# Dealing the softmax row maxima of four head groups as one sequence over the expert mixture and the attention

### Which function is being tuned?

```python
xn = layernorm(x)                                  # x: 1 x 1024 x 256
# attention: Qf, Kf are 16 heads of 16 numbers, scaled per head
scores = einsum('bhqd,bhkd->bhqk', Qf, Kf) / sqrt(16)
scores = where(causal, scores, -inf)
att = einsum('bhqk,bhkd->bhqd', softmax(scores), V) @ W_proj.T
# mixture: 8 experts, cw holds the weights of the top two per token
a = silu(einsum('td,edf->tef', xn, gate_w)) * einsum('td,edf->tef', xn, up_w)
y = einsum('ted,te->td', einsum('tef,efd->ted', a, down_w), cw) * 4
out = x + att + y
```

### Which lines change?

The 160 pieces of the four groups become one sequence, dealt over the mixture's units 3 to 15 and the attention's units of groups 0 to 2 (the last three of group 2 excepted), in proportion to a number given for each unit (`room`): 4200 for a mixture unit, and in the attention 6 per query column plus 420, less 1600 or 1000 where VectorE also normalises or turns back an output. The cost of a piece is its columns plus 112 per masked and 64 per unmasked head. A share that would run over a group's end is cut there, so that joining and turning happen wherever a group's last piece falls. The instructions themselves stay as they are.

Worked out from the two versions' lists (pieces, and their score columns per head):

| where | pieces before | pieces after | columns before | columns after |
|---|---|---|---|---|
| mixture | 53 | 66 | 24,064 | 30,208 |
| attention group 0 | 40 | 38 | 18,432 | 17,408 |
| attention group 1 | 40 | 35 | 18,432 | 15,872 |
| attention group 2 | 27 | 21 | 12,800 | 10,240 |

A mixture unit that had 3 to 5 pieces now has 4 to 6. Group 0's join moves from mixture unit 12 to unit 10, group 1's from unit 8 of attention group 0 to unit 4, group 2's from unit 8 of group 1 to unit 7, and group 3's stays at unit 8 of group 2.

```diff
--- before.py
+++ after.py
@@ -138,32 +138,67 @@
     return [items[n * k // 3:n * (k + 1) // 3] for k in range(3)]
 
 
-MAX_COST = [64 + len(u[5]) * u[3] for u in MAXU]
-
-
 MIX_FIRST = 3
 TAIL = 3
-MIX_MAX = [range(0)] * MIX_FIRST + spread(MAX_COST, [1] * (len(MIXU) - TAIL - MIX_FIRST))
-ATT_SLOTS = [u[3] + 128 for u in ATTU]
-ATT_MAX = spread(MAX_COST, ATT_SLOTS[-TAIL:] + ATT_SLOTS[:-TAIL])
+
+
+def max_cost(unit):
+
+    qt, k0, wc, w, piece, heads = unit
+    return len(heads) * (w + (112 if k0 + w == (qt + 1) * P else 64))
+
+
+def room(g, i):
+
+    if g < 0:
+        return 4200 if i >= MIX_FIRST else 0
+    if g == G - 2 and i >= NATT - TAIL or g > G - 2:
+        return 0
+    n = g * NATT + i
+    other = 1600 if n >= 2 and (n - 2) % NATT in HALF_ENDS else 1000 if n >= 4 and (n - 4) % NATT in HALF_ENDS else 0
+    return max(6 * ATTU[i][3] + 420 - other, 0)
+
+
+def shares():
+
+
+    out = spread([max_cost(u) for u in MAXU] * G,
+                 [room(-1, i) for i in range(len(MIXU))] + [room(g, i) for g in range(G - 1) for i in range(NATT)])
+    for s in range(len(out) - 1):
+        edge = out[s].start // len(MAXU) * len(MAXU) + len(MAXU)
+        if out[s].stop > edge:
+            out[s], out[s + 1] = range(out[s].start, edge), range(edge, out[s + 1].stop)
+    return out
+
+
+SHARES = shares()
+
+
+def share(g, i):
+
+    s = i if g < 0 else len(MIXU) + g * NATT + i
+    return SHARES[s] if 0 <= s < len(SHARES) else range(0)
 
 
 def slot_maxima(g, i):
 
-    n = NATT if g >= 0 else len(MIXU)
-    if i < n - TAIL:
-        of, k = g + 1, ATT_MAX[TAIL + i] if g >= 0 else MIX_MAX[i]
-    else:
-        of, k = g + 2, ATT_MAX[i - (n - TAIL)]
-    return [(of, j) for j in k] if of < G else []
+    return [divmod(k, len(MAXU)) for k in share(g, i)]
+
+
+def joins(g, i):
+
+    k = share(g, i)
+    return k.stop // len(MAXU) - 1 if len(k) and k.stop % len(MAXU) == 0 else None
 
 
 def turns(g, i):
 
-    return g + 1 < G and i == (NATT if g >= 0 else len(MIXU)) - TAIL - 1
-
-
-IN_MIXTURE = NMAX + ATT_MAX[TAIL - 1].stop
+    if g < 0:
+        return joins(g, i - 1)
+    return joins(g, i - 1) if i else joins(-1, len(MIXU) - 1) if g == 0 else joins(g - 1, NATT - 1)
+
+
+IN_MIXTURE = share(-1, len(MIXU) - 1).stop + sum(turns(-1, f) is not None for f in range(len(MIXU)))
 
 
 def max_banks():
@@ -861,8 +896,8 @@
             for f in range(len(MIXU)):
                 parts = thirds(slot_maxima(-1, f))
                 mix_gate(f)
-                if f and turns(-1, f - 1):
-                    split_max(0)
+                if turns(-1, f) is not None:
+                    split_max(turns(-1, f))
                 for gi in parts[0]:
                     row_max(*gi)
                 if f >= 1:
@@ -874,8 +909,8 @@
                     mix_high(f)
                 for gi in parts[2]:
                     row_max(*gi)
-                if turns(-1, f):
-                    join_max(0)
+                if joins(-1, f) is not None:
+                    join_max(joins(-1, f))
             def add_mixture(b):
 
                 r = xs[:, 2 * b:2 * b + 2, :].rearrange("p t c -> p (t c)")
@@ -955,8 +990,8 @@
                 for i in range(NATT):
                     maxima = slot_maxima(g, i)
                     n = g * NATT + i
-                    if i and turns(g, i - 1):
-                        split_max(g + 1)
+                    if turns(g, i) is not None:
+                        split_max(turns(g, i))
                     if n >= 2 and (n - 2) % NATT in HALF_ENDS:
                         normalise(half_of(n - 2), maxima)
                     else:
@@ -964,8 +999,8 @@
                             row_max(*gi)
                     if n >= 4 and (n - 4) % NATT in HALF_ENDS and half_of(n - 4) < 2 * G - 2:
                         turn_back(half_of(n - 4))
-                    if turns(g, i):
-                        join_max(g + 1)
+                    if joins(g, i) is not None:
+                        join_max(joins(g, i))
                     if g == G - 2 and i >= NATT - 2:
                         for b in (2 * (i - NATT + 2), 2 * (i - NATT + 2) + 1):
                             add_mixture(b)
@@ -1080,8 +1115,8 @@
                 parts = thirds(slot_maxima(-1, f))
                 pe.wait_ge(ew_lo, e + 1)
                 gate_or_up(f, GATEB, 0, gate_used, gate_mm)
-                if f and turns(-1, f - 1):
-                    turn_max(0)
+                if turns(-1, f) is not None:
+                    turn_max(turns(-1, f))
                 if f == 1:
                     pe.wait_ge(prep_lo, lows(len(PREP) - 1))
                     pe.wait_ge(prep_hi, len(PREP))
@@ -1155,12 +1190,12 @@
                 pe.wait_ge(row_in[g], 16 * ROW_DMAS)
                 for i in range(NATT):
                     todo = slot_maxima(g, i)
-                    turning = i > 0 and turns(g, i - 1)
+                    turning = turns(g, i)
                     for e in range(len(ENTRY_HEADS[i])):
                         scores(g, i, e)
-                        if turning and e == 1:
-                            turn_max(g + 1)
-                        if todo and (e or not turning):
+                        if turning is not None and e == 1:
+                            turn_max(turning)
+                        if todo and (e or turning is None):
                             row_scores(*todo.pop(0))
                     for gi in todo:
                         row_scores(*gi)
```

### What does the profiler show before the change?

The page is one execution under the profiler, slowest core; times in us unless marked ns, Lnnn a source line. Parts: engine busy times, 40 slices in busy tenths (PEclk is TensorE's granted clock), DMA queues, the critical chain, the costliest instruction groups (busy, mean ns, idle before and its releaser), DMA issues.

```text
span 251.8 us, 4029 instructions
## 1 busy us (share of the span) xinstructions
PE 234.6 (93%) x1359; PEld 157.1 (62%) x1359; DVE 174.9 (69%) x515; ACT 117.4 (47%) x239; POOL 122.7 (49%) x173
## 2 busy tenths in 40 slices
PE   7769999989899999999899999999999999999981
PEld 2359876778787878788755555545554453666541
DVE  2995764467777686887679998899988995116033
ACT  2147853320202213000366757567675678785830
POOL 8268972967686984844332600546005370263100
PEclk9979999999999999999999999999999999999997
DMA  6922049969750499510000002950000000001102
GB/s 202 405 85 105 3 78 231 268 134 129 129 168 1 95 146 138 124 47 0 3 1 0 0 8 27 150 82 1 7 3 0 0 3 7 0 3 49 35 3 85
DMA packets 6990, 18.59 MB, mean 74 GB/s; under 512 B 1708, under 2 KB 2220, under 8 KB 6068
## 3 DMA queue, kind: packets, MB, share of 16 engines
q1 hardware_dynamic: 6376, 17.60, 31.4%
q10 hardware_dynamic: 592, 0.71, 0.9%
HBM read 10.77 MB, written 1.08 MB: 47 GB/s over the span
## 4 chain that ended last, share of the span: by engine, by line
PE 40%; DVE 18%; POOL 16%; DMA 7%; issue 7%; ACT 5%; SPq 5%; DVEq 0%; ACTq 0%; POOLq 0%
PE banks L1128 12%; PE banks L1111 10%; PE banks L1039 6%; DMA cwb<-cw_scratch 5%; DVE banks L837 5%; POOL act_t L477 4%; DVE mx L832 4%; PE banks L1061 3%; ACT prob L637 3%; PE banks L1147 3%; SPq L329 3%; POOL gate_up_lo L460 3%; PE banks L1021 2%; DMA xs<-in_x 2%; PE banks L1073 2%
## 5 line engine op out<-in xcount | busy, mean ns | idle before, releaser
L637 ACT ACTIVATE prob<-banks 128x512 f32<-128x512 f32 (+2 forms) x160 | 76.9, 560 | 31.1 <-PE banks L1111 30.8
L1039 PE MATMUL banks<-k_stack,q_stack 128*128 128x512 f32 (+3 forms) x192 | 62.6, 358 | 3.3 <-DVE mx L837 1.9
L837 DVE CUSTOM_DVE_ANT_0 banks<-banks,mask_w 128x128 f32<-128x128 f32 (+3 forms) x128 | 59.4, 512 | 2.0 <-PE banks L1039 1.5
L499 POOL TENSOR_SCALAR_AFFINE_SELECT prob<-prob 128x256 f32<-128x256 f32 x64 | 25.3, 406 | 71.6 <-ACT prob L637 70.9
L1111 PE MATMUL banks<-q_stack,k_stack 128*128 128x512 f32 (+2 forms) x160 | 58.5, 404 | 0.0
L1111 PEld LDWEIGHTS banks<-q_stack,k_stack 128*128 128x128 f32 x160 | 28.6, 188 | 31.2 <-ACT prob L637 22.5
L832 DVE TENSOR_REDUCE mx<-banks 128x1 f32<-128x512 f32 x64 | 41.5, 682 | 5.0 <-PE banks L1039 4.9
L1039 PEld LDWEIGHTS banks<-k_stack,q_stack 128*128 128x128 f32 x192 | 34.7, 188 | 14.1 <-DVE mx L837 6.8
L1128 PE MATMUL banks<-prob,v_aug 128*32 128x512 f32 (+3 forms) x384 | 40.9, 497 | 1.5 <-ACT prob L637 1.1
L615 ACT ACTIVATE act_t<-banks 128x512 f32<-128x512 f32 x16 | 9.6, 598 | 48.6 <-PE banks L1061 48.4
L482 POOL TENSOR_TENSOR act_lo<-act_t,act_hi 128x512 fp32r<-128x512 f32 x15 | 19.3, 1287 | 21.3 <-DVE act_hi L820 21.3
(11 more groups left out here) (151 smaller groups left out, 334.6 us busy)
## 6 DMA issues: line engine op xcount, KB each, us to landing
cwb<-cw_scratch SPq DMA_DIRECT2D x16, 256.0 KB, 5.0
eraw<-in_w_exp SPq DMA_DIRECT2D x4, 768.0 KB, 7.2
q_stack<-qT_hi SPq DMA_DIRECT2D x16, 128.0 KB, 4.7
k_stack<-kT_hi SPq DMA_DIRECT2D x16, 128.0 KB, 4.8
xs<-in_x SPq DMA_DIRECT2D x1, 1024.0 KB, 4.8
q_stack<-qT_lo SPq DMA_DIRECT2D x8, 128.0 KB, 4.8
k_stack<-kT_lo SPq DMA_DIRECT2D x8, 128.0 KB, 6.5
xs<-in_x SPq DMA_DIRECT2D x3, 256.0 KB, 4.7
```

The lines of the kernel that those rows point to most:

```text
L499: pool.affine_select(out=part, in_=part, compare_op=ALU.is_ge, fill=0.0, base=0, pattern=[[0, 2], [1, P]], channel_multiplier=-1).then_inc ...
L637: nc.scalar.activation(prob[n % 3][:, heads[0]:heads[-1] + 1, 0:w], STB[s % 4][:, 0:len(heads) * w].rearrange("p (h q) -> p h q", h=len(he ...
L837: ins = nc.vector.tensor_tensor_reduce(src, src, mask_w[:, HALF - w:HALF], 1.0, MASKED, ALU.add, ALU.max, mx[g % 2][:, piece, slot(hh), qt ...
L1039: ins = nc.tensor.matmul(max_bank(g, i)[:, j * wc:(j + 1) * wc], qst[g % 3][:, slot(hh), qt * P:(qt + 1) * P], kst[g % 3][:, hh // 2, k0:k ...
```

### What were the times without the change?

| | |
|---|---|
| median of 3 runs | 253.9 us (252.93 to 254.34) |
| the profiled execution | 253.56 us, span 251.8 us |
| TensorE busy | 234.6 us (93%) |
| VectorE busy | 174.9 us (69%) |
| ScalarE busy | 117.4 us (47%) |
| GpSimd busy | 122.7 us (49%) |
| first and last gate or up product of the mixture start at | 36.6 and 118.1 us |
| last join of maxima (group 3) starts at | 207.9 us |

### What did the forecast say?

The prediction took VectorE's in-order list to set the pace in both stages: +4.7 us in the mixture and -6.2 us in the attention sum to -1.5 us, giving 252.4 us, range 249.2 to 256.0.

### What happened to the run time?

Run time went up by 2.6%.

The kernel after the change takes 259.83 us (median of 6 runs, 259.2 to 262.63) against 253.7 us before (median of 6, 252.93 to 254.34): a ratio of 1.0259, with a 95% interval of 1.0221 to 1.0297. It is slower by 6.1 us, where 1.5 us less were forecast.

What follows compares the result with a forecast made beforehand.

Steps and rivals of the forecast that it cites:

- 1.5 us less: Whole kernel: the sum of +4.7 us in the mixture and -6.2 us in the attention; chance of faster 0.48.
- 4.7 us more: Mixture: 7.7 us of added VectorE work, less about 3 us taken back by its waits for GpSimd.
- 6.2 us less: Attention: of 7.7 us gained by removing VectorE's pieces, 6.2 us kept because TensorE is close behind.
- The loop through VectorE in the mixture: Mixture: next gate product waits behind row scores for a bank VectorE must free; added maxima lengthen this loop.
- VectorE's wait for the tanh: Mixture: about 1.1 us idle per unit, 13.5 us in 12 units; added maxima do not fill it.
- What the mixture absorbs: Mixture: only VectorE's waits for GpSimd, 4.0 us at most, absorb added work; 3 of 7.7 us assumed.
- What paces the attention: Attention: VectorE, busy 11.93 and 12.05 of 13 us, sets the pace; removal pays nearly in full, 7.7 us.
- TensorE as close behind: Attention: TensorE is busy 12.54 to 12.79 of 13 us by modelled ends, so only 6.2 us is kept.
- The dealing: Mixture and attention: dealing the pieces evenly by room was counted as nothing.
- The other side: Mixture takes all 7.7 us, TensorE holds the attention's gain at 4.5 us: 257.1 us; chance of slower 0.28.
- the 4.5 us allowed there: Attention, in the strongest way to a loss: TensorE's own work holds the gain at 4.5 us.

### Why was the prediction wrong?

**The main cause.** The mixture took in 13 more pieces of row maxima, 7.8 us of VectorE's work, and absorbed next to none of it, while the attention, relieved of 7.0 us of VectorE's work, became only 1.8 us shorter (85.54 to 83.70 us); 4.7 us more and 6.2 us less were forecast. With the move alone, the maxima left in the attention dealt by query width, the mixture was 8.7 us longer (92.31 against 83.57) and the attention 2.7 us shorter (82.80 against 85.54), and the kernel took 259.51 us. That is most of the measured 6.1 us. With the kernel after changed only in how the unit with the turn is dealt, the mixture was still 7.3 us longer (90.86) and the kernel took 259.2 us. Dealing the pieces by room adds 0.9 us in the attention (83.70 against 82.80) in the profiles.

**The loop through VectorE in the mixture.** The prediction said that a piece added to a mixture unit lengthens the unit, and does not fill VectorE's wait for the tanh. That held: the wait was 1.2 us a unit (15.4 us in 13 waits) where it had been 1.1 (13.5 in 12). That VectorE alone sets the pace there did not hold: with half of every reduction left out of the kernel before, the mixture lost 11.8 us of VectorE's work and became 2.7 us shorter.

**What the mixture absorbs.** The prediction let VectorE's waits for GpSimd, 4.0 us, take back 3 of the 7.7 us. This step failed. They fell by 1.2 us, and VectorE's waits for TensorE rose in their place: from 0.2 to 3.1 us in the profile of the kernel after, and to 1.2 us when the unit with the turn was dealt otherwise. In that last run VectorE's waits summed to 17.6 us, against 17.7 before, and the mixture was 7.3 us longer, with 7.8 us more of VectorE's work. TensorE makes the scores of each added piece as well, and at 79.67 of 83.57 us it had little room by its rows; the prediction counted no time for it. Halving the reductions in both kernels left 5.2 us of what the added pieces cost, 7.3 to 8.7 us at full width.

**The turn.** The prediction did not look at where the turn of group 0, TensorE's transpose of the group's joined maxima, lands. It moved from a mixture unit with five pieces to one with six, and a third of six is two. The second piece needs the bank that holds the turned maxima, and TensorE, with the up product behind it, stood 1.21 us until VectorE had split them. After that its granted clock read 0.50 in a stretch of 2 us, the lower of its two levels, 1.2 GHz, where the unit with one piece ahead of the up product kept 1.00. But stops of 2.00 us in the same profile, and of 1.62 us at the turn with halved reductions, left the clock at 1.00, so what made it fall stays open. The Trainium skill's page "TensorE: Matmul & The Clock Gate" (section "What's actually happening") has an idle array set back to 1.2 GHz. The trace agrees in the level, and in that the fall came after a stop. The unit took 8.96 us against 7.36, and dealing it otherwise took 1.45 us off the mixture in the profiles; in the timed runs 259.2 us against 259.83, which the intervals do not tell apart. One timed run of the kernel after, at a mean clock of 0.998, cannot have had the low clock in this unit, and at 259.2 us it was still 5.5 us slower than the kernel before. So the turn is not the main cause.

**What paces the attention.** The prediction read VectorE's 12 of 13 busy us as the pace, and kept 6.2 of the 7.7 us that went away. This step failed too, and by more: 1.8 us came back. VectorE's waits there grew from 9.3 to 14.2 us. With half of every reduction left out of the kernel before, VectorE lost 21.5 us of work in the attention, and the attention 4.4 us: some 0.2 us for each us. With half of the row scores left out it lost 2.3 us. So neither engine alone is the pace; a busy share of 89% (75.81 of 85.54 us) hid that TensorE was fuller, 83.34 us. The prediction named TensorE as close behind and yet took off only 1.5 us for it. Relieving VectorE gave more than relieving TensorE, 4.4 against 2.3 us, but for 5% of the stage's time its busy share fell from 89% to 67% (54.36 of 81.12 us), so this share does not measure how much comes back. The Trainium skill's page "Perfetto Trace Analysis" (section "Identifying the Most-Contended Engine") would have the engine with the highest occupancy optimized first, and judges TensorE not by its matmul time but by other measures, its weight loads among them. These are at 54% here (45.84 of 85.54 us), so by this rule VectorE comes first; the runs agree in the order of the two gains, and their size is what the measurement decides.

**The dealing.** The prediction counted the dealing by room as nothing. With 107 pieces in the attention and the mixture as before, it made the attention 4.5 us longer (90.01 against 85.54) and the kernel 258.47 us. It loads units of 512 queries with up to 2,688 columns, where the kernel before gave at most 2,048, and leaves most units of 128 queries empty. VectorE's waits for row scores grew from 6.2 to 7.9 us, and 1.7 us of waits for GpSimd came on top. With 94 pieces, as in the change, the cost is 0.9 us. So neither half of the change paid by itself, and the two do not add: with the dealing by room the move gives the attention 6.3 us (90.01 to 83.70), with the dealing by width 2.7.

**The other side.** The strongest way to a loss was put at 257.1 us, from the mixture taking every piece in full, 7.7 us. The mixture did about that, 7.3 us without the stop at the turn and 8.7 with it, and the attention gave 1.8 us, less than the 4.5 us allowed there.

What stays open: how much of an added piece's price in the mixture is VectorE's and how much TensorE's, and what part GpSimd has. In the mixture of the kernel before, the chain of work followed back from the end lies for 28% on the transfer of the routing weights and GpSimd's product with them, in the kernel after for 13%; no run took work off GpSimd.

### What carries over to other kernels?

A high busy share does not say that an engine alone sets the pace when engines hand each other banks: take half of one engine's work out of each stage and time the stages, before work is moved between them. Price a moved piece on every engine that handles it, with the waits it makes at the new place, and do not expect that taking work from a stage pays what adding it costs: here it paid less. When a list is dealt anew, look at what lands beside the rare steps, such as a turn that holds one of two banks.

### What did the runs show of the hardware?

That TensorE's clock could fall after a stop of 1.21 us was not expected. It read 0.50 from 104 to 106 us and 0.75 in the next 2 us, and on the chain of waits the 12 matmuls of a down product took 2.20 us instead of the 1.44 us of the unit after it:

```profile
102.73 1.81 PE banks L1096 x6
...
105.40 2.20 PE banks L1108 x12
...
111.78 1.44 PE banks L1108 x12
```

These rows are of the chain of the kernel after (start, duration, line); the six matmuls of the up product, L1096 at 102.73, took 1.81 us, where the gate product of the same unit took 1.41. The fall stood at the same unit in two kernels with the same mixture lists, but the length of a stop alone does not decide it: in unit 1 of the kernel after TensorE stood longer, and the clock was 1.00 in each stretch of 2 us from 42 to 50 us, of which one is shown:

```profile
46.41 0.50 PE L1096 MATMUL banks<-xnT_hi,gate_up_hi 128*128 128x512 f32 x1 [2.00 <-DVE act_t L848]
...
46.00:48.00 2.00, 1.59 (x7) 1.32 (x8) 0.95 (x2) 0.00 (x0) 2.00 (x2) 1.00 0.71 188
```
